# A DLRM tower on one core: layer 2 with the batch on partitions, layer 3 as VectorE accumulated sums

### What does this kernel compute?

```python
s = jnp.sum(e, axis=-1)                          # e: [2048, 32, 64] gathered rows
z = s[:, ROW] * s[:, COL]                        # [2048, 496], all pairs i < j
h = jnp.concatenate([z, dense_ctx], axis=1)      # [2048, 512]
h = jnp.maximum(h @ W_top1 + b_top1, 0.0)        # [2048, 512]
h = jnp.maximum(h @ W_top2 + b_top2, 0.0)        # [2048, 256]
y = h @ W_top3                                   # [2048, 1]
```

### What does the change do?

Layer 2 takes each 128x128 block of `h1T` as the stationary operand and 256 columns of `w2` as the moving one, so that the batch lies on the partitions of the result; one bank of `psH` holds two tiles of 256 outputs. VectorE adds the bias, which is now a row spread over all partitions, and does ReLU, the product with `w3` and the sum over the 256 outputs in one operation for each tile, whose accumulated sum goes straight to `y_sb`. `layer3` and ScalarE's last copy are gone. The last block of `h1T` of each group is added and rectified in two pieces of 256 columns. `b2` and `w3` (128 KB each now) are loaded behind the middle tables, and the picks and takes of the next group are spread over all four layer-1 blocks.

```diff
+def h1_columns(m):
+    return [slice(0, GB)] if m < MT1 - 1 else [slice(0, GB // 2), slice(GB // 2, GB)]
+
+
+
+TAKES_BESIDE = ((0, 1), (2,), (3,), (4,))
+
+
+def h1_pieces(g, m, half):
+
+    return (MT1 + 1) * g + m + 1 + (half if m == MT1 - 1 else 0)
...
-        h2T = slots[:, :, :].rearrange("p s c -> p (s c)")[:, 0:GROUPS * MT2 * GB].rearrange(
-            "p (g m b) -> p g m b", g=GROUPS, m=MT2)
+        tail = slots[:, :, :].rearrange("p s c -> p (s c)")[:, 0:6 * H2]
+        h2 = tail[:, 0:4 * H2].rearrange("p (r t j) -> p r t j", r=2, t=2)
+        b2_sb, w3_sb = tail[:, 4 * H2:5 * H2], tail[:, 5 * H2:6 * H2]
...
+            sp.wait_ge(mid_summed, pieces(NMID))
+            sp.dma_start(b2_sb, b2).then_inc(d_last, 16)
+            sp.dma_start(w3_sb, w3).then_inc(d_last, 16)
+            sp.wait_ge(y_made, TILES)
...
-                    act.wait_ge(h1_added, MT1 * g + m + 1)
-                    act.activation(h1T[:, g % 2, m, :], h1T[:, g % 2, m, :], ACT.Relu).then_inc(h1_ready, 1)
+                    for i, b in enumerate(h1_columns(m)):
+                        act.wait_ge(h1_added, h1_pieces(g, m, i))
+                        act.activation(h1T[:, g % 2, m, b], h1T[:, g % 2, m, b], ACT.Relu).then_inc(h1_ready, 1)
                     for j in late_hot(g, m):
                         mid_hot(j)
-                for m in range(MT2):
-                    n_h = l1_done(GROUPS + g) + m
-                    act.wait_ge(h_done, n_h + 1)
-                    act.activation(h2T[:, g, m, :], psH[:, n_h % 2, :], ACT.Relu,
-                                   bias=b2_sb[:, m:m + 1]).then_inc(h2_ready, 1)
-                    if m == 0:
-                        for j in late_hot(g, MT1):
-                            mid_hot(j)
-                        if g + 1 < GROUPS:
-                            for c in range(KE):
-                                copy_zT(GROUPS + g + 1, c)
-            act.wait_ge(y_done, GROUPS)
-            act.activation(y_sb[:, :], psY, ACT.Copy).then_inc(y_copied, 1)
...
-                v.tensor_tensor(h1T[:, g % 2, m, :], psH[:, n % 2, :], h1part[:, g, m, :],
-                                ALU.add).then_inc(h1_added, 1)
+                for b in h1_columns(m):
+                    v.tensor_tensor(h1T[:, g % 2, m, b], psH[:, n % 2, b], h1part[:, g, m, b],
+                                    ALU.add).then_inc(h1_added, 1)
...
+            def outputs(g, m):
+
+                n = l1_done(GROUPS + g) + m
+                dve.wait_ge(h_done, n + 1)
+                if g == 0 and m == 0:
+                    dve.wait_ge(d_last, 32)
+                u = MT2 * g + m
+                if u >= 2:
+
+                    dve.wait_ge(y_made, 2 * (u - 1))
+                v.tensor_tensor(h2[:, m, :, :], psH[:, n % 2, :].rearrange("p (t j) -> p t j", t=2),
+                                b2_sb.unsqueeze(1).to_broadcast([P, 2, H2]), ALU.add).then_inc(h2_ready, 1)
+                dve.wait_ge(h2_ready, u + 1)
+                for t in (0, 1):
+                    tile = g * GT + 2 * m + t
+                    v.scalar_tensor_tensor(out=h2[:, m, t, :], in0=h2[:, m, t, :], scalar=0.0, in1=w3_sb,
+                                           op0=ALU.max, op1=ALU.mult,
+                                           accum_out=y_sb[:, tile:tile + 1]).then_inc(y_made, 1)
...
+                outputs(g, 0)
+                outputs(g, 1)
...
-                    pe.wait_ge(h1_added, g * MT1 + i + 1)
+                    pe.wait_ge(h1_added, h1_pieces(g, i, 1))
...
-            def layer2(g, m, c0, c1):
+            def layer2(g, m, t0, t1):
+
                 n = l1_done(GROUPS + g) + m
-                if c0 == 0:
+                if t0 == 0:
                     h_bank_free(n)
-                for c in range(c0, c1):
-                    pe.wait_ge(h1_ready, MT1 * g + c + 1)
-                    last = t_.matmul(psH[:, n % 2, :], w2_sb[:, c, m * P:(m + 1) * P], h1T[:, g % 2, c, :],
-                                     start=(c == 0), stop=(c == MT1 - 1))
-                if c1 == MT1:
+                for t in range(t0, t1):
+                    for c in range(MT1):
+                        pe.wait_ge(h1_ready, h1_pieces(g, c, m))
+                        b = (2 * m + t) * P
+                        last = t_.matmul(psH[:, n % 2, t * H2:(t + 1) * H2], h1T[:, g % 2, c, b:b + P],
+                                         w2_sb[:, c, :], start=(c == 0), stop=(c == MT1 - 1))
+                if t1 == 2:
                     last.then_inc(h_done, 1)
-
-            def layer3(g):
-                if g == 0:
-
-                    pe.wait_ge(taken, SMALL_PICKS + MID_PICKS)
-                pe.wait_ge(h2_ready, MT2 * (g + 1))
-                for t in range(GT):
-                    for c in range(MT2):
-                        last = t_.matmul(psY[:, g * GT + t:g * GT + t + 1], h2T[:, g, c, t * P:(t + 1) * P],
-                                         w3_sb[:, c:c + 1], start=(c == 0), stop=(c == MT2 - 1))
-                last.then_inc(y_done, 1)
...
-                    if g == GROUPS - 1 and m in (0, 1):
-                        layer3(m)
                     if g + 1 < GROUPS:
                         for k in TAKES_BESIDE[m]:
                             mid_pick((g + 1) * NMID + k)
                     for j in late_hot(g, m):
                         mid_dist(j)
-                layer2(g, 0, 0, MT1)
+                layer2(g, 0, 0, 2)
                 for j in late_hot(g, MT1):
                     mid_dist(j)
                 if g + 1 < GROUPS:
                     transposes(GROUPS + g + 1, 0)
-                    layer2(g, 1, 0, 2)
+                layer2(g, 1, 0, 1)
+                if g + 1 < GROUPS:
                     transposes(GROUPS + g + 1, 1)
-                    layer2(g, 1, 2, MT1)
-                else:
-                    layer2(g, 1, 0, MT1)
-            layer3(GROUPS - 2)
-            layer3(GROUPS - 1)
```

More of the change, by code:

```diff
@@ L147, in late_hot @@
     return [j] if g < GROUPS - 2 else []
-TAKES_BESIDE = ((0, 1), (2, 3), (4,), ())
+def h1_columns(m):
[3 more added lines that the diff above has]
+    return (MT1 + 1) * g + m + 1 + (half if m == MT1 - 1 else 0)
 def l1_done(u):
@@ L242, in dlrm_tower @@
         assert n_last <= min(BATCH // 2, GT * SCOLS)
-        n_h2 = GROUPS * MT2 * GB
+        n_h2 = 6 * H2
         rows_last = [x.rearrange("p (f t d) -> p f t d", f=NBIG - NFIRST, t=GT) for x in [rows_a, rows_b] + [
@@ L253, in dlrm_tower @@
         w1_sb = sb("w1_sb", [P, K1 // P, H1], F32)
-        w3_sb = sb("w3_sb", [P, H2 // P], F32)
         b1_sb = sb("b1_sb", [P, MT1], F32)
-        b2_sb = sb("b2_sb", [P, MT2], F32)
         y_sb = sb("y_sb", [P, TILES], F32)
@@ L262, in dlrm_tower @@
         psH = ps("psH", [P, 2, 512])
-        psY = psL[:, 0, 0:TILES]
         d_ids = sem("d_ids")
@@ L300, in dlrm_tower @@
         h2_ready = sem("h2_ready")
-        y_done = sem("y_done")
-        y_copied = sem("y_copied")
+        y_made = sem("y_made")
+        d_last = sem("d_last")
         block = ctx.enter_context(nc.Block())
@@ L316, in _ @@
             sp.dma_start(b1_sb[:, :], b1).then_inc(d_vec, 16)
-            sp.dma_start(b2_sb[:, :], b2).then_inc(d_vec, 16)
-            sp.dma_start(w3_sb[:, :], w3).then_inc(d_vec, 16)
             sp.dma_start(w1_sb[:, :, :], w1).then_inc(d_w1, 16)
@@ L333, in _ @@
                     mid_half(k, i)
-            sp.wait_ge(y_copied, 1)
+            sp.wait_ge(mid_summed, pieces(NMID))
+            sp.dma_start(b2_sb, b2).then_inc(d_last, 16)
+            sp.dma_start(w3_sb, w3).then_inc(d_last, 16)
+            sp.wait_ge(y_made, TILES)
             sp.dma_start(out, y_sb[:, :]).then_inc(d_out, 16)
@@ L464, in _ @@
                     small_hot(g, i)
-            act.wait_ge(d_vec, 48)
+            act.wait_ge(d_vec, 16)
             act.wait_ge(taken, SMALL_PICKS)
@@ L474, in _ @@
                 for m in range(MT1):
-                    act.wait_ge(h1_added, MT1 * g + m + 1)
-                    act.activation(h1T[:, g % 2, m, :], h1T[:, g % 2, m, :], ACT.Relu).then_inc(h1_ready, 1)
+                    for i, b in enumerate(h1_columns(m)):
+                        act.wait_ge(h1_added, h1_pieces(g, m, i))
+                        act.activation(h1T[:, g % 2, m, b], h1T[:, g % 2, m, b], ACT.Relu).then_inc(h1_ready, 1)
                     for j in late_hot(g, m):
                         mid_hot(j)
-                for m in range(MT2):
-                    n_h = l1_done(GROUPS + g) + m
-                    act.wait_ge(h_done, n_h + 1)
-                    act.activation(h2T[:, g, m, :], psH[:, n_h % 2, :], ACT.Relu,
-                                   bias=b2_sb[:, m:m + 1]).then_inc(h2_ready, 1)
-                    if m == 0:
-                        for j in late_hot(g, MT1):
-                            mid_hot(j)
-                        if g + 1 < GROUPS:
-                            for c in range(KE):
```

(21 more changed lines are left out.)

### What did one profiled run look like?

One profiled execution on the slowest core, in us unless ns is written; L12 is line 12 of the kernel. 1 busy time (PEld: TensorE's weight loads), 2 busy tenths in 40 slices (PEclk: granted clock), 3 DMA queues, 4 the chain that ended last, 5 costly groups with the idle time before them and its releaser, 6 DMA issues.

```text
span 230.7 us, 3183 instructions
## 1 busy us (share of the span) xinstructions
PE 169.0 (73%) x1200; PEld 92.3 (40%) x1200; DVE 119.8 (52%) x329; ACT 79.8 (35%) x144; POOL 95.4 (41%) x106
## 2 busy tenths in 40 slices
PE   0397967948799739758510169829993999999996
PEld 0242235736644224322310146314452455446546
DVE  1899902796899989900110555154051906831300
ACT  2299934752256244413100022032330451232221
POOL 2606574000377747772777004743575371000000
PEclk9997555995999988958955558976998899999998
DMA  7999999999618951110111000101111010000000
GB/s 205 422 414 419 400 381 390 309 315 229 128 23 321 370 212 27 25 28 14 25 28 23 11 0 13 26 17 17 23 22 26 6 28 13 0 3 0 0 0 1
DMA packets 6878, 28.34 MB, mean 123 GB/s; under 512 B 2448, under 2 KB 2800, under 8 KB 5200
## 3 DMA queue, kind: packets, MB, share of 16 engines
q1 hardware_dynamic: 3024, 21.32, 23.7%
q0 software_dynamic: 3616, 6.36, 13.7%
q10 hardware_dynamic: 224, 0.47, 0.6%
HBM read 28.14 MB, written 0.01 MB: 122 GB/s over the span
## 4 chain that ended last, share of the span: by engine, by line
PE 46%; DVE 14%; issue 13%; another core or an unknown queue 10%; POOL 7%; DMA 5%; ACT 5%; SPq 0%; DVEq 0%
PE psH L841 13%; PE psH L831 11%; POOL rows L350 7%; PE psD L757 5%; PE psL L780 5%; DVE msums L574 4%; PE psL L794 4%; DVE unread L590 3%; PE psL L853 3%; DMA rows<-in_big,ids_sb 3%; ACT area L418 2%; DMA q_sb<-in_qconst 2%; PE psZ L808 2%; PE psD L761 1%
## 5 line engine op out<-in xcount | busy, mean ns | idle before, releaser
L831 PE MATMUL psH<-mask_z,w_sb 128*128 128x512 f32 x128 | 67.0, 654 | 5.3 <-ACT mask_z L445 4.2
L350 POOL DMA_INDIRECT rows<-in_big,ids_sb x32 | 31.4, 980 | 45.7 <-PE psL L780 23.7
L350 POOL DMA_INDIRECT slots<-in_big,ids_sb x32 | 30.2, 943 | 33.7 <-PE psH L831 19.7
L590 DVE SCALAR_TENSOR_TENSOR unread<-q_sb,lom,psL 128x98 bf16<-128x98 f32 x80 | 20.2, 312 | 44.9 <-remote 27.1
L831 PEld LDWEIGHTS psH<-mask_z,w_sb 128*128 128x128 f32 x128 | 25.8, 209 | 31.3 <-issue 20.8
L841 PE MATMUL psH<-lot,w_sb 128*128 128x512 f32 x64 | 32.3, 647 | 4.8 <-DVE lot L684 4.8
L794 PE MATMUL psL<-msums,hotm 128*128 128x98 bf16 x80 | 12.8, 215 | 21.2 <-DVE unread L590 13.0
L684 DVE TENSOR_TENSOR lot<-psH,lot 128x512 f32<-128x512 f32 x16 | 11.0, 689 | 32.9 <-PE psH L831 26.2
L445 ACT ACTIVATE mask_z<-psZ 128x512 f32<-128x512 f32 x16 | 9.5, 596 | 42.3 <-PE psZ L808 27.1
L757 PE MATMUL psD<-featAT,hotc_sb 96*128 96x512 bf16 x44 | 19.6, 554 | 2.3 <-ACT mask_z L418 1.5
L574 DVE TENSOR_REDUCE msums<-slots 128x49 f32<-128x3136 f32 x6 | 20.4, 3411 | 0.0
(11 more groups left out here) (67 smaller groups left out, 254.3 us busy)
## 6 DMA issues: line engine op xcount, KB each, us to landing
slots<-in_mid SPq DMA_DIRECT2D x8, 1568.0 KB, 29.2
lot<-in_small SPq DMA_DIRECT2D x4, 1568.0 KB, 13.5
slots<-in_mid POOLq DMA_DIRECT2D x2, 1568.0 KB, 23.9
w_sb<-in_w SPq DMA_DIRECT2D x1, 1024.0 KB
rows<-in_big,ids_sb POOLq DMA_INDIRECT x32
w_sb<-in_w SPq DMA_DIRECT2D x1, 512.0 KB
slots<-in_big,ids_sb POOLq DMA_INDIRECT x32
hotc_sb<-in_hotc ACTq DMA_DIRECT2D x1, 384.0 KB
```

The source lines that it names most:

```text
L350: pool.indirect_dma_start(out=rows[:, f, t, :] if f < NFIRST else rows_last[t // GT][:, f - NFIRST, t % GT, :], out_offset=None, in_=big[f ...
L590: last = v.scalar_tensor_tensor(out=unread[:, n % 2, t, :], in0=iota, scalar=lom[:, tile, k:k + 1], in1=psL[:, n % 2, t * QM:(t + 1) * QM] ...
L831: last = t_.matmul(psH[:, n % 2, :], w1_sb[:, k0 + c, m * P:(m + 1) * P], zT[:, u % 2, c, :], start=(c == 0), stop=(c == KE - 1))
```

### How long did it take before?

| quantity | value |
| --- | --- |
| median of 3 runs | 235.6 us (234.3 to 235.64) |
| profiled execution, its own time | 232.55 us |
| its span in the profile | 230.7 us |
| mean granted TensorE clock | 0.84 |
| PE busy | 169.0 us (73%) |
| DVE busy | 119.8 us (52%) |
| ACT busy | 79.8 us (35%) |
| POOL busy | 95.4 us (41%) |

### What was predicted before the run?

From about 178 us TensorE was taken to bound the kernel, unless VectorE fell behind. Layer 3's 6.84 us plus the copy's 0.2 less a 1.6 us tail gave about 5.4 us gained: 230.2 us, range 227.3 to 234.3.

### Did it help?

Change in run time: -3.2%.

The changed kernel took 226.46 us in the median (224.84 to 228.84, 10 runs); the kernel before, measured again beside it, 234.66 us (231.99 to 236.85, 10 runs). The ratio is 0.9681, with a 95% interval of 0.9628 to 0.9735: 7.5 us faster (6.2 to 8.7). Measured once more in another set of runs, the same two kernels gave 225.69 and 230.84 us, ratio 0.976 (0.9717 to 0.9804): 5.5 us (4.5 to 6.5).

A forecast was written before the change was run, and what follows sets the result against it.

The forecast's parts named there:

- what the sum put at nothing outside the last group: Before the end: VectorE's extra 1.6 us twice a group falls where it waits for TensorE; counted as nothing.
- the 5.4 forecast: Whole kernel: 6.84 us of layer 3 plus 0.2 of copy less a 1.6 us tail, about 5.4 us gained.
- From about 178 us on the chain of waits is TensorE: Through both last groups TensorE is hardly ever idle; work taken off it there comes off the end, unless VectorE falls behind.
- Layer 3 lies wholly on the path and is worth 6.84 us: Last group's stage: all four groups of layer 3 lie there, 6.84 us removed from TensorE.
- the copy's 0.2: End of kernel: ScalarE's last copy, about 0.2 us, goes too.
- Layer 2 costs the same the other way round: Layer 2 on TensorE: 32 records of 256 columns take 6.9 us, against 6.87 for sixteen of 512; weight loads stay hidden.
- The tail is 1.6 us: End of kernel: VectorE's bias addition, 0.69 us, two accumulating operations of 0.4 each and two waits add 1.6 us.
- Before the end VectorE's new work costs nothing, because it waits for TensorE there anyway: Before the end: 1.6 us twice a group counted as nothing; the second bank is freed before layer 1 asks for it.
- VectorE stood still for 6.06 us in the middle of a take, on something outside the core: A VectorE stop, not counted in the sum; the longer instruction list moves such a stop or adds one.
- The stop feared in the final operations: Final bias and sum operations: a further 5 to 6 us stop, unhidden, would end the kernel at about 237 us.

### Why was the prediction right in direction and too small?

The forecast was 230.2 us, 5.4 us below the 235.6 then known, with a range of 227.3 to 234.3; 226.46 us was measured. Of the 3.7 us between the two about 1 is the level: the kernel before had 234.66 us beside it.

The main cause of the outcome is that layer 3 left TensorE's list at the end of the kernel. In the trace, from the first matmul of layer 1 of the last group to the last computing instruction, the kernel takes 15.32 us where it took 20.99: 3.57 us out of the layer-1 blocks of the last group, and 2.15 us at the end, where VectorE's 1.53 us stand for 3.68 us of matmuls and a copy. The kernel before with layer 3 cut to one of its eight matmuls a group was 4.8 us faster (3.3 to 6.3). The second cause is the new order of the picks, the matmuls that fetch the next group's row sums: alone in the kernel before, it gained 2.4 us (1.5 to 3.2).

The step that failed is what the sum put at nothing outside the last group. The move of the picks, which the diff shows, had no term at all, and it is worth 2.4 us. VectorE's new work before the end was counted as free, and with the picks in their old places the change gained 2.6 us (1.3 to 3.9) and not the 5.4 forecast.

Point by point:

- **From about 178 us on the chain of waits is TensorE.** Not quite: in the kernel before it passes through VectorE's takes from 193.20 to 195.20 us, between two pairs of picks of group 2. This is a place where the order of the picks counts; the reading passed over it.
- **Layer 3 lies wholly on the path and is worth 6.84 us.** Right. It was one column of work behind each load of 128 columns, and TensorE was the chain: the last group and the end became 5.67 us shorter, which is 6.84 and the copy's 0.2 less the new tail of 1.53, within 0.2 us.
- **Layer 2 costs the same the other way round.** Right: 6.92 against 6.87 us a group, though it loads twice as many stationary blocks. A matmul record of 256 columns follows the last at 0.216 us, and the load hides behind it, though its own record is 0.219 us long in the mean; bf16 loads of 128x128 last 0.106. The Trainium skill, page "TensorE: Matmul & The Clock Gate", section "Weight-path perf modes — Fast Weight Load (FWL) and DoubleRow", says that the fast load is used for 128 weights that are not FP32; the two durations agree with it.
- **The tail is 1.6 us.** Right: 1.53. The accumulating operations of 256 columns followed each other at 0.35 us, estimated at 0.4.
- **Before the end VectorE's new work costs nothing, because it waits for TensorE there anyway.** Failed, as said above, where the picks stay in their old places. With the sums of the first three groups left out there, the kernel had 0.9808 of the time before instead of 0.9887, 1.8 us better, with intervals that touch. One trace of the old order shows a way: TensorE's signal for layer 2 came 3 us late, so the bias addition and the sums of group 1, 1.5 us, ran ahead of group 2's first addition and takes, and the stretch from layer 1 to layer 2 of group 2 took 11.95 us instead of 10.53. Where that signal came in time, in the kernel after, the same work was over 0.28 us before VectorE's next input was there, as the prediction had it.
- **The move of the picks.** It had no term. It gained 2.4 us in the kernel before. Inside the change it is worth about 2.9 us with the sums (0.9887 to 0.976) and 2.6 without them (0.9808 to 0.9695). In which groups it gains isn't shown. Group 2 took 0.8 us less after than before (9.74 for 10.53), but from its first picks to layer 2 it took as little in the old order with the sums left out (8.03 us in both), and groups 0 and 1 are dominated by the stops of the last section. Whether the new order also takes off the loss by VectorE's sums isn't shown either: in the new order the kernel without them gained 7.1 us, the one with them 7.5 and 5.5.
- **The size.** Two measurements of the same change, 7.5 us (6.2 to 8.7) and 5.5 (4.5 to 6.5), barely meet. The forecast 5.4 us fits the second and not the first, and where it fits it is partly luck: two terms that the sum didn't have, a gain and a loss, oppose each other. A gain of 2.3% on a kernel whose executions spread by 2% (231.99 to 236.85 us) also needed a wider range for its level.
- **VectorE stood still for 6.06 us in the middle of a take, on something outside the core.** Wrong in both halves. It stood between two takes, and what it waited for was TensorE's signal (below). The stop feared in the final operations didn't come; the last group has no picks.
- VectorE's sums read two operands of SBUF while GpSimd issues gathers. The Trainium skill, page "SBUF — State Buffer", section "Who interferes with whom", says that a VectorE instruction with two SBUF inputs contends with a GpSimd instruction that reads SBUF. No slowing shows here: 0.42 us for the operation at 161.56 us, with GpSimd's gather issues at 161.07 and 162.32, and 0.42 at the end, where GpSimd is idle. Whether a gather's issue reads SBUF at that moment the trace doesn't tell.

### What carries over to other kernels?

In this kernel a matmul with one moving column cost what its weight load takes (32 records in 3.48 us, 0.11 each, as much as a transpose of 128 columns); where the result can lie with the batch on partitions, the product with a vector is an accumulated sum on an engine that has room, and only the last such sum stands in the end. Work moved to an in-order engine is priced by what it is put in front of, more than by its duration: look at the first instruction behind it that another engine waits for, and at how many buffers lie between. And when a diff also moves work around, give every move its own term in the sum, since here the smallest edit, one tuple, was worth 1%.

### What did the runs show of the hardware that was not expected?

VectorE's long stops are stops of TensorE's signals. In the kernel after, TensorE's records and VectorE's are, from the two timelines (start us, us, engine, line, operation):

```profile
147.32 0.21 PE L817 MATMUL psL<-msums,hotm 128*128 128x98 bf16 x1
...
147.82 0.20 PE L817 MATMUL psL<-mlast,hotm 128*128 128x98 bf16 x1
...
148.08 1.88 PE L854 MATMUL psH<-mask_z,w_sb 128*128 128x512 f32 x4
```

```profile
149.95 0.69 DVE L686 TENSOR_TENSOR lot<-psH,lot 128x512 f32<-128x512 f32 x1 [0.43 <-PE psH L854]
154.29 0.32 DVE L591 SCALAR_TENSOR_TENSOR unread<-q_sb,lom,psL 128x98 bf16<-128x98 f32 x1 [3.65 <-remote]
```

The pick is issued by 147.9 us; the take that waits for it starts at 154.29. The semaphore events of the same trace, TensorE's three counters:

```
picked     148.45 (pick 7)            154.27 (pick 8)         154.49 (pick 9)
dist_done  148.49                     154.30                  154.52
h_done     149.92 (layer 1, block 2)  154.36 (layer 1, block 3)
```

(The three counters count finished picks, the matmuls that prepare a later pick's one-hot operand, and finished blocks of `psH`.) The matmuls from pick 8 to behind pick 9 have their records between 147.3 and 150.7 us, but their increments come in a bunch within 0.25 us, 4 to 6 us later. The gathers' semaphores go on meanwhile. The profile calls the wait "remote": no record lies at the time of the event. The trace before and those of the experiments have such a bunch at the same picks (in the kernel before at 152.3 us, where VectorE stood for 6.06 us), and a second one between 171 and 181 us; seven of the eight have a gap of 8 to 17 us between two pick signals that lies between 110 and 130 us. The two bunches come behind runs of 12 or 24 bf16 matmuls 45 ns apart, while gathers are issued. A run of picks isn't needed, though: with the old order and no sums four float32 transposes, done by 185.3 us and with layer 2 and no picks ahead of them, are signalled at 188.17, and TensorE stands 0.84 us for what hangs on them. After GpSimd's last gather (between 185 and 192 us, by the trace) the runs of picks are signalled within about 1 us, and the last group, without picks, shows no such stop.

A stop can cost more than its length, since TensorE runs short of work and its clock falls. In the kernel after TensorE was busy for 1.47 us of the 3.6 from 151.7 us on, the granted clock went from 2.4 to 1.2 GHz at 155.34 and came back at 162.17, and ten records of layer 2 in this stretch took 4.63 us, where they take 2.16 in the last group. What holds the increments wasn't tried, and a trace can't tell whether they come late in an execution that isn't profiled. The stops set much of how the groups before the last differ from trace to trace, so only the stretch behind them can be compared between two single traces.
